# Patches loaded once, weight splits moved on GpSimd, the hidden product kept in PSUM: a two-layer vision tower on one core

**Profiler page.** How to read it: one execution, slowest core, us unless ns; L and a number is a source line. 1 busy time by engine, 2 the same in 40 slices (tenths; PEclk the granted TensorE clock), 3 DMA queues, 4 the chain that set the end, 5 groups by cost and what they waited for, 6 DMA issues and landing times. The chain is left out here.

```text
span 550.4 us, 8356 instructions
## 1 busy us (share of the span) xinstructions
PE 404.3 (73%) x2525; PEld 272.2 (49%) x2554; DVE 405.5 (74%) x860; ACT 206.4 (37%) x467; POOL 255.3 (46%) x183
## 2 busy tenths in 40 slices
PE   0756963857767764299955998788996699999880
PEld 0744741544446544156635663348753466666550
DVE  0368589799999976067858447787899988888782
ACT  1541346533653102045522522131452254455440
POOL 0069913555555691712238999761169411111120
PEclk9977786798999895599996799897898899999996
DMA  8985650000000016251115672641573121111003
GB/s 211 292 300 165 219 196 0 2 0 1 1 0 2 0 45 236 73 190 51 51 38 156 206 267 82 238 157 39 158 290 86 34 68 41 34 42 34 25 22 105
DMA packets 26945, 57.18 MB, mean 104 GB/s; under 512 B 4592, under 2 KB 15888, under 8 KB 26640
## 3 DMA queue, kind: packets, MB, share of 16 engines
q1 hardware_dynamic: 16208, 42.07, 22.9%
q10 hardware_dynamic: 8400, 9.89, 6.7%
q0 software_dynamic: 2304, 4.80, 2.7%
HBM read 50.10 MB, written 10.42 MB: 110 GB/s over the span
## 5 line engine op out<-in xcount | busy, mean ns | idle before, releaser
L403 PE MATMUL ps<-big 128*128 (+8 forms) x1381 | 262.7, 328 | 79.3 <-DVE big L1249 32.1
L403 PEld LDWEIGHTS ps<-big 128*128 128x128 bf16 (+4 forms) x1409 | 144.8, 114 | 153.7 <-issue 58.0
L1050 POOL TENSOR_TENSOR big<-big 128x1536 bf16<-128x1536 f32 (+3 forms) x34 | 72.3, 2128 | 45.3 <-DMA big<-in_ex 39.2
L1086 POOL DMA_INDIRECT by_token<-big,tag_to x28 | 28.0, 1001 | 130.1 <-DVE big L1323 88.8
L1105 POOL TENSOR_TENSOR big<-big 128x1152 f32<-128x1152 f32 x23 | 60.4, 2626 | 59.4 <-DVE big L1249 59.4
L944 ACT ACTIVATE big<-ps 128x256 f32<-128x256 f32 x87 | 33.4, 384 | 98.8 <-PE ps L403 78.2
L1249 DVE TENSOR_TENSOR_SCAN big<-big,ps 128x576 f32<-128x576 f32 x48 | 64.9, 1353 | 6.3 <-ACT big L878 0.6
L403 PE MATMUL ps<-big,ident 128*128 128x288 f32 x192 | 55.8, 438 | 1.0 <-DVE big L1282 1.0
L878 ACT ACTIVATE big<-big,negA 128x280 f32<-128x280 f32 x96 | 42.3, 517 | 30.5 <-DVE big L1249 30.5
L921 ACT ACTIVATE big<-ps 128x512 bf16<-128x512 bf16 x87 | 51.9, 597 | 4.4 <-PE ps L616 4.4
L1059 POOL TENSOR_TENSOR big<-land 64x768 bf16<-64x768 f32 (+1 forms) x34 | 44.7, 1316 | 2.8
(11 more groups left out here) (154 smaller groups left out, 432.7 us busy)
## 6 DMA issues: line engine op xcount, KB each, us to landing
big<-in_ex SPq DMA_DIRECT2D x9, 768.0 KB, 4.7
land<-in_ex SPq DMA_DIRECT2D x18, 384.0 KB, 3.1
big<-in_ex SPq DMA_DIRECT2D x9, 576.0 KB, 6.4
big<-in_ex SPq DMA_DIRECT2D x8, 512.0 KB, 4.5
land<-in_ex SPq DMA_DIRECT2D x16, 256.0 KB, 2.7
big<-sorted ACTq DMA_DIRECT2D x31, 129.0 KB, 2.1
big<-in_ex SPq DMA_DIRECT2D x8, 384.0 KB, 5.8
sorted<-in_blank SPq DMA_DIRECT2D x1, 2709.0 KB, 10.7
```

Source lines behind the costliest of these rows:

```text
L403: return nc.tensor.matmul(o_, l, r, start=start, stop=stop)
L1050: link(PV.tensor_tensor(wpair[L][:, e, lo:hi, 0], wf32[L][:, e, lo:hi], wpair[L][:, e, lo:hi, 1], ALU.subtract))
```

**Old kernel.**

| What | Value |
|---|---|
| time, median of 3 runs | 553.59 us |
| the profiled execution: its own time, its span | 552.25 us, 550.4 us |
| TensorE clock granted, mean over the span | 0.882 of full speed |
| busy: PE, DVE, ACT, POOL | 404.3, 405.5, 206.4, 255.3 us |
| DMA moved | 57.18 MB |

**Task.**

```python
xr = patches(x)                                        # [16, 36, 768]
h = rms(einsum('bnd,ed->bne', rms(xr, g_in), W_proj) + b_proj, g_out)
n = layernorm(h)                                       # norm 0
#   scan: state = state * exp(dt * A) + (dt * x) * B;  y_t = sum_s state * C
h = h + scan(n) @ W_out.T
n = layernorm(h)                                       # norm 1
h = h + p_max * (silu(n @ w1[e]) * (n @ w2[e]) @ w3[e])        # e = argmax, hidden 512
n = layernorm(h)                                       # norm 2 ("the third norm")
h = h + attention(n, 12 heads)
n = layernorm(h)                                       # norm 3
f = lambda n, e: silu(min(n @ W1[e], 10)) * clip(n @ W3[e], -10, 10) @ W2[e]   # hidden 768
h = h + f(n, shared) + sum(weight[e] * f(n, e) for e in top2)
```

**Patch.**

1. The patches are loaded only channels first (`xT`); the second copy, tokens first (`xtok`, 1728 KB), goes. The squares for the first RMS norm are now taken by ScalarE from `xT`, summed over its six blocks by VectorE, and over the partitions by TensorE with a column of ones.
2. Of layer 1's splits, expert 0 waits for the first layer norm, experts 1 to 6 are put part by part behind the scan's products, and expert 7 stays behind the sort.
3. In the experts, up is clipped and multiplied in place in PSUM, ScalarE makes the high part from there, and VectorE subtracts from there. A third PSUM bank (7) is used for gate and up, and TensorE waits for `h_split` of the chunk three back instead of SiLU and clip of the chunk two back.
4. Layer 2's splits start after the third norm's output instead of its input. Layer 1's tiles are unrolled on every engine.

```diff
-        xtok = big[0:TP, work_at + PK * T:work_at + PK * T + NT * PD].rearrange("p (n d) -> p n d", n=NT)
+        xsq = big[:, work_at + PK * T:work_at + 2 * PK * T].rearrange("p (k t) -> p k t", k=PK)
+        xsum = big[:, work_at + 2 * PK * T:work_at + 2 * PK * T + T]
+        ones = sb("ones", [P, 1])
...
+        def hidden_bank(chunks, q, c):
+            return (0, 1, 7)[c if chunks == 3 else q % 3]
...  TensorE: embedding
+            def token_squares(n):
+                pe.wait_ge(sem("x2_sum"), n + 1)
+                for i in range(n * (NT // 2), (n + 1) * (NT // 2)):
+                    last = mm(ps[0:TP, 6 + n, i:i + 1], xsum[:, i * TP:(i + 1) * TP], ones[:, :], True, True)
+                last.then_inc(sem("x2_mm"), 1)
...
                 last.then_inc(sem("tok_mm"), 1)
+                if i % 3 == 1:
+                    token_squares(i // 3)
...  TensorE: gate_up
+                    if isinstance(n, int) and q == 2:
+                        pe.wait_ge(sem(f"slots{L}"), 1)
+                    if not isinstance(n, int) or q >= 3:
+                        pe.wait_ge(sem(f"h_split{L}"), q - 2)
-                    ge(pe, sem(f"silu_done{L}"), q - 1)
-                    ge(pe, sem(f"up_done{L}"), q - 1)
-                    o_ = ps[:, r, 0:2 * CHUNK]
+                    o_ = ps[:, hidden_bank(CH, q, c), 0:2 * CHUNK]
...  ScalarE: embedding
-            load(xtok, "xtok")
...
-            act.wait_ge(sem("ld_xtok"), 16)
-            for i in range(NT):
-                link(nc.scalar.activation(junk[:, i % 2, :], xtok[:, i, :], ACT.Square,
-                                          accum_out=ssq[:, 0, i:i + 1]), 1 if i < NT - 1 else 0)
-            rsqrt(ssq[:, 1, :], ssq[:, 0, :], lnv[:], 1.0 / PD).then_inc(sem("r_in"), 1)
+            for n in range(2):
+                act.wait_ge(sem(f"ld_xT{n}"), 16)
+                nc.scalar.activation(xsq[:, :, n * TH:(n + 1) * TH], xT[:, :, n * TH:(n + 1) * TH],
+                                     ACT.Square).then_inc(sem("x2_made"), 1)
+            for n in range(2):
+                act.wait_ge(sem("x2_mm"), n + 1)
+                m = slice(n * (NT // 2), (n + 1) * (NT // 2))
+                rsqrt(ssq[:, 1, m], ps[0:TP, 6 + n, m], lnv[:, m], 1.0 / PD).then_inc(sem("r_in"), 1)
...  ScalarE: experts
-                        ge(act, sem(f"h_split{L}"), q - 1)
-                        nc.scalar.activation(t.gs[:, r, :], ps[:, r, 0:CHUNK], ACT.Silu).then_inc(sem(f"silu_done{L}"), 1)
+                        if not isinstance(n, int) or q >= 2:
+                            act.wait_ge(sem(f"h_made{L}"), q - 1)
+                        nc.scalar.activation(t.gs[:, r, :], hidden[:, 0:CHUNK], ACT.Silu).then_inc(sem(f"silu_done{L}"), 1)
...
+                        act.wait_ge(sem(f"h_made{L}"), q + 1)
+                        if not isinstance(n, int) or q >= 2:
+                            act.wait_ge(sem(f"th_mm{L}"), q - 1)
+                        nc.scalar.activation(t.hb[:, r, 0, :], hidden[:, CHUNK:2 * CHUNK],
+                                             ACT.Copy).then_inc(sem(f"h_high{L}"), 1)
...  GpSimd
-            split(0, 0)
             pool.wait_ge(sem("tok_mm"), NT)
...
-            for e in range(1, SPLIT_EARLY):
-                split(0, e)
+            pool.wait_ge(sem("ln_xn"), NT)
+            split(0, 0)
             for u in range(UNITS - 1):
...
                 PV.tensor_tensor(w, w, Cb[:, q * QUAD:(q + 1) * QUAD, :], ALU.mult).then_inc(sem("prod_done"), 1)
-            for e in range(SPLIT_EARLY, SPLIT_MID):
-                split(0, e)
+                pool.wait_ge(sem("prod_done"), u + 1)
+                split(0, 1 + u // 4, [u % 4])
+            split(0, SPLIT_MID - 1, [3])
             sort(0)
...
-            pool.wait_ge(sem("h_new"), 3 * NT)
+            pool.wait_ge(sem("ln_xn"), 3 * NT)
             for e in range(SPLIT_ATTN):
                 split(1, e)
...  VectorE: embedding
-            dve.wait_ge(sem("r_in"), 1)
+            for n in range(2):
+                dve.wait_ge(sem("x2_made"), n + 1)
+                V.tensor_reduce(xsum[:, n * TH:(n + 1) * TH], xsq[:, :, n * TH:(n + 1) * TH].rearrange("p k t -> p t k"),
+                                AX_X, ALU.add).then_inc(sem("x2_sum"), 1)
...
             def embed(i):
                 dve.wait_ge(sem("tok_mm"), i + 1)
+                dve.wait_ge(sem("r_in"), i // (NT // 2) + 1)
...  VectorE: experts
-                            V.tensor_scalar(t.up[:, r, :], up_ps, LIMIT, -LIMIT, ALU.min,
+                            V.tensor_scalar(up_ps, up_ps, LIMIT, -LIMIT, ALU.min,
                                             ALU.max).then_inc(sem(f"up_done{L}"), 1)
...
-                            V.scalar_tensor_tensor(t.hf[:, r, :], t.gs[:, r, :], SILU_LIMIT, t.up[:, r, :], ALU.min,
+                            V.scalar_tensor_tensor(up_ps, t.gs[:, r, :], SILU_LIMIT, up_ps, ALU.min,
                                                    ALU.mult).then_inc(sem(f"h_made{L}"), 1)
...
-                            V.tensor_tensor(t.hf[:, r, :], up_ps, t.gs[:, r, :], ALU.mult).then_inc(sem(f"up_done{L}"), 1)
-                        ge(dve, sem(f"th_mm{L}"), q - 1)
-                        V.tensor_copy(t.hb[:, r, 0, :], t.hf[:, r, :]).then_inc(sem(f"h_high{L}"), 1)
+                            V.tensor_tensor(up_ps, up_ps, t.gs[:, r, :], ALU.mult).then_inc(sem(f"h_made{L}"), 1)
                         dve.wait_ge(sem(f"h_high{L}"), q + 1)
-                        V.tensor_tensor(t.hb[:, r, 1, :], t.hf[:, r, :], t.hb[:, r, 0, :],
+                        V.tensor_tensor(t.hb[:, r, 1, :], up_ps, t.hb[:, r, 0, :],
                                         ALU.subtract).then_inc(sem(f"h_split{L}"), 1)
```

More of the change, by code:

```diff
@@ L301, in sweep @@
             lay = LAYERS[L]
+            if L == 0:
+                for n in range(lay.tiles):
+                    step(n, n % 2)
+                return
             start = lay.start
@@ L419, in transposes @@
                         last.then_inc(sem("ln_tr"), 1)
+            def token_squares(n):
[3 more added lines that the diff above has]
+                last.then_inc(sem("x2_mm"), 1)
+            pe.wait_ge(sem("consts"), 2)
             pe.wait_ge(sem("wg_ready"), 1)
@@ L597, in gate_up @@
                 def gate_up(n, par, c, e):
-                    q, r = CH * n + c, (CH * par + c) % 2
+                    q = CH * n + c
                     if c == 0:
                         ge(pe, sem(f"xT_done{L}"), n + 1)
-                    ge(pe, sem(f"silu_done{L}"), q - 1)
-                    ge(pe, sem(f"up_done{L}"), q - 1)
-                    o_ = ps[:, r, 0:2 * CHUNK]
+                    if isinstance(n, int) and q == 2:
[3 more added lines that the diff above has]
+                    o_ = ps[:, hidden_bank(CH, q, c), 0:2 * CHUNK]
                     for k, (xk, part) in enumerate(split):
@@ L685, in step @@
                             down(q - 3, (CH * par + c + 1) % 2, n - back, (par + back) % 2, (c - 3) % CH, recent[back])
[L687 to L691, removed]
+                sweep(pe, L, step)
                 Q = CH * lay.tiles
@@ L817, in rsqrt @@
                 return nc.scalar.activation(dst, tmp, ACT.Exp, scale=-0.5)
-            act.wait_ge(sem("consts"), 1)
-            act.wait_ge(sem("ld_xtok"), 16)
-            for i in range(NT):
-                link(nc.scalar.activation(junk[:, i % 2, :], xtok[:, i, :], ACT.Square,
-                                          accum_out=ssq[:, 0, i:i + 1]), 1 if i < NT - 1 else 0)
-            rsqrt(ssq[:, 1, :], ssq[:, 0, :], lnv[:], 1.0 / PD).then_inc(sem("r_in"), 1)
+            act.wait_ge(sem("consts"), 2)
+            for n in range(2):
[6 more added lines that the diff above has]
+                rsqrt(ssq[:, 1, m], ps[0:TP, 6 + n, m], lnv[:, m], 1.0 / PD).then_inc(sem("r_in"), 1)
             for i in range(NT):
@@ L941, in step @@
                         q, r = CH * n + c, (CH * par + c) % 2
+                        hidden = ps[:, hidden_bank(CH, q, c)]
                         act.wait_ge(sem(f"gu_mm{L}"), q + 1)
-                        ge(act, sem(f"h_split{L}"), q - 1)
-                        nc.scalar.activation(t.gs[:, r, :], ps[:, r, 0:CHUNK], ACT.Silu).then_inc(sem(f"silu_done{L}"), 1)
+                        if not isinstance(n, int) or q >= 2:
+                            act.wait_ge(sem(f"h_made{L}"), q - 1)
+                        nc.scalar.activation(t.gs[:, r, :], hidden[:, 0:CHUNK], ACT.Silu).then_inc(sem(f"silu_done{L}"), 1)
                         if c == 0 and not (isinstance(n, int) and n == lay.tiles - 1):
@@ L1088, in place @@
                     in_offset=None).then_inc(sem(f"placed{L}_{par}"), 16)
-            split(0, 0)
             pool.wait_ge(sem("tok_mm"), NT)
-            pool.wait_ge(sem("r_in"), 1)
+            pool.wait_ge(sem("r_in"), 2)
             PV.memset(xpad[:, :, :, 0:CONV - 1], 0.0).then_inc(sem("pads_clear"), 1)
```

(19 more changed lines are left out.)

**Effect.** Change in run time: -6.2%.

The changed kernel takes 519.89 us (median of 4 runs, 519.23 to 520.41) where the kernel before took 553.3 us in runs on the same chip: the ratio is 0.9385, with a 95% interval of 0.935 to 0.942. The prediction was 519 us in a range of 508 to 535 us. The profiled execution after has a span of 517.0 us. The lines of code have moved: the norm's output L1177 is now L1207, the scan L1249 is L1279, the product L1105 is L1129, the clip, multiply and low part L1350, L1355 and L1364 are L1380, L1385 and L1390, and the cast L1362 of VectorE is L974 of ScalarE.

What follows compares the result with a forecast made beforehand. VectorE was taken to bound the kernel in several places where GpSimd splits weights beside it. Gains of 3.5, 7, 2.5, 7.5, 11 and 3.5 us, about 35, less 1 us for the scan, gave 519 us, range 508 to 535 us.

Steps and rivals of the forecast that it cites:

- the sum of 34 us: Whole kernel: gains of about 35 us, less 1 us for the scan, giving 519 us.
- the third bank: Experts' later tiles: a third PSUM bank removes TensorE's short waits, 3 to 4 us (3.5 in the sum).
- the product in PSUM: Layer 2's experts: multiply and cast run free of GpSimd, stage at TensorE's pace, 10 to 12 us (11 in the sum).
- The splits slow VectorE: Norm outputs: six operations take 1.79 us alone, 4.85 (first) and 9.32 (third) beside splits; moving returns about 3 and 7.5 us.
- About 7 us in the first norm and the convolution: Layer 1's splits moved away: about 3 us back in the first norm, some 4 us in the convolution.
- 2.5 us after the scan: Stage after the scan: moving the splits gives back 2 to 3 us, 2.5 in the sum.
- The scan is the price: Scan: split parts fill GpSimd's 1.66 us pauses between products, just keeping pace; 1 us off the gain.
- the way to a slower kernel: Scan: split parts slow 24 units from 4.3 to 6 us each, adding 41 us; chance of slower by over 0.5%: 0.04.
- The patches come 5 us earlier: Kernel start: without the second copy, the first matmul, waiting 16.55 us for patches, comes 5 us earlier; 3.5 in the sum.
- 1 to 2 us go back: Before the first norm: the longer path to its factors gives back 1 to 2 us of the earlier start.

**Why the prediction was right.**

The main cause of the 33.4 us is that VectorE's operations are no longer stretched by GpSimd's splits in the places that the change cleared. Beside a split, the norm's output, the convolution's multiply-adds and the experts' multiply and cast, all with their tensors in SBUF, took up to 7 times as long as without one (the cast 2.09 us against 0.29 us, the six operations of a norm's output 9.32 us against 1.79 us). Not every operation on SBUF did: the norm's statistics, one batch_norm_stats of 96x192, took 0.35 us beside a split and 0.35 us without (timeline before, a split running from 31.24 us on):

```profile
31.27 0.35 DVE L1168 BATCH_NORM_STATS2 bn<-h 96x6 f32<-96x192 f32 x1
```

Layer 1's splits moved behind the scan's products are worth 14.7 us (with them put back alone the kernel took 534.62 us, not 519.89), the experts' product in PSUM 9.1 us (528.99 us with it, the two banks and the cast on VectorE put back), and the later start of layer 2's splits 6.1 us (525.98 us). The patches loaded once are a cause of their own, worth 4.5 us (524.43 us with the second copy put back).

The mechanisms were right; that the sum of 34 us came within 1 us of the 33.4 us is in part luck. Three terms were too large by 7.6 us together (the third bank by 3.1, the stretched fourth norm, which had no term, by 3.3, the product in PSUM by 1.2), and the others too small by about 7 us.

*The splits slow VectorE; six operations of a norm's output take 1.79 us alone and up to 9.32 us beside splits.* Right. After the change the first three norms' outputs take 1.8 us each. With the splits put back alone the first takes 6.33 us. The fourth, which was undisturbed before, now takes 5.07 us, because the seventh split runs beside it: the move gave 3.3 us back there, which the prediction did not see. With the splits started earlier the fourth norm was back at 1.79 us.

*About 7 us in the first norm and the convolution, 2.5 us after the scan.* Both a little small: 8.3 and 3.2 us between the same marks of the two traces. Another 1.8 us, from the end of the convolution to the first scan (19.9 us before, 18.0 us after), were not in the sum. They are not the splits': with these put back alone the stretch also took 18.0 us, and in three of the runs whose code is unchanged up to there it took 19.7 us, so that it differs from one execution to the next.

*The scan is the price, 1 us, as GpSimd just keeps pace.* Right in the mechanism, and the price was nothing: the scan's stage was 0.2 us shorter after. GpSimd's busy time in 110 us of it rose from 60.0 to 96.8 us and VectorE's only from 100.79 to 101.43 us (the view by windows: us, then the busy time of each engine with its instructions, granted clock, DMA share and GB/s; before, then after):

```profile
81.00:191.00 110.00, 74.46 (x354) 49.71 (x355) 100.79 (x104) 52.06 (x126) 60.00 (x23) 0.89 0.00 1
```

```profile
67.00:177.00 110.00, 76.51 (x355) 51.19 (x356) 101.43 (x104) 52.05 (x126) 96.80 (x55) 0.88 0.21 72
```

The scan takes 1.35 us in both. It has one input in SBUF and the other in PSUM. That the split parts would slow the scan's operations, to 560 us, was the way to a slower kernel that the prediction named; it did not happen.

*In layer 2's experts, a product in PSUM is free of GpSimd, worth 11 us.* Right, 9.8 us over the first seven tiles. That it is the place of the operands was shown from two sides. With the product in PSUM and the cast given back to VectorE the kernel took 519.19 us, so the cast's move to ScalarE is worth nothing. With the product back in SBUF and the last two experts' splits left out (their tiles then use another expert's weights) it took 517.98 us, so two banks and VectorE's longer list cost nothing either, unless GpSimd splits beside them. The product in SBUF with three banks and the splits in place was not run. With two banks VectorE was busy for 47.6 of the 49.9 us of the first seven tiles, and a third bank takes no work off it; so the bank can hardly have won the 9.8 us.

The Trainium skill, "SBUF — State Buffer", section "Who interferes with whom", has the rule: VectorE shares a pair of SBUF ports with GpSimd; an instruction with two SBUF inputs meets GpSimd's reads, one in a two-port mode (copies, casts and tensor_scalar can be) meets GpSimd too, and one with at most one SBUF input outside those modes does not. The rows here agree: the multiply took 2.70 us with both inputs in SBUF and 0.43 us with one in PSUM, the cast 2.09 us from SBUF and 0.42 us from PSUM, each beside a split.

*The third bank takes away 3 to 4 us of TensorE's waits in the later tiles.* This is the term that was mis-sized: the stretch from the seventh tile to the end gave 0.4 us (105.7 us before, 105.3 us after), and with two banks put back it took 105.9 us. The waits view had put TensorE's pauses there down to VectorE's clip, which frees a bank. After the change, with three banks, the pauses are still there and are put down to another operation (before, then after, 62 us of the later tiles: engine and line, waited for, us in total, times, longest):

```profile
PE ps L403 <- DVE big L1350: 3.1, 4, 0.8
```

```profile
PE ps L413 <- DVE big L1390: 2.9, 4, 0.8
```

TensorE is busy for 57.3 us of these 62 before and 57.6 us after. The pause comes once in two tiles, which is one round of the loop, ahead of the same matmuls (0.7 to 0.8 us in both). In both traces the operation that it is put down to belongs to a younger chunk than the one whose bank is wanted. Before, the wanted clip had ended at 474.1 us, and TensorE stood still from 475.6 to 476.3 us; after, the wanted low part had ended at 440.1 us, and it stood still from 442.0 to 442.7 us (the wanted operation, TensorE's last work and its next, before and then after):

```profile
473.69 0.42 DVE L1350 TENSOR_SCALAR big<-ps 128x256 f32<-128x256 f32 x1
474.92 0.67 PE L403 MATMUL ps<-big 128*128 x6
476.32 1.28 PE L403 MATMUL ps<-big 128*128 x4 [0.73 <-DVE big L1350]
```

```profile
439.70 0.42 DVE L1390 TENSOR_TENSOR big<-ps,big 128x256 bf16<-128x256 f32 x1 [0.45 <-ACT big L974]
441.33 0.67 PE L413 MATMUL ps<-big 128*128 x6
442.74 1.28 PE L413 MATMUL ps<-big 128*128 x5 [0.73 <-DVE big L1390]
```

So the bank was free, and a third could not help. What is left, as far as the code shows, is the loop's own work on registers, in which TensorE reads the experts of the next tiles; no run isolated that.

*The patches come 5 us earlier, and 1 to 2 us go back.* The net was right, 3.8 us in the traces (3.2 to 4.9 us over the five executions that share this code) and 4.5 us by undoing it alone, from two terms that were both too small: the first matmul came 7.7 us earlier and 3.9 us went back. ScalarE takes its instructions in order, and the factors of the second half of the tokens stand ahead of the first tokens' norms; VectorE sits idle for it (the timeline after; in brackets the idle time before and what ended it):

```profile
22.51 0.26 ACT L833 ACTIVATE lnv<-ps,eps 96x3 f32<-96x3 f32 x1 [5.86 <-PE ps L413]
```

```profile
23.95 0.41 DVE L1189 SCALAR_TENSOR_TENSOR h<-h,ssq,gout 96x192 f32<-96x192 f32 x1 [6.42 <-ACT ssq L834]
```

The sums that the second factors need were ready at 16.6 us; their products stand behind the fifth tile in TensorE's order.

**What to carry to other kernels.**

When GpSimd does elementwise work in SBUF, place it beside stages in which VectorE's operations have an operand in PSUM, or leave VectorE's intermediate in PSUM where GpSimd must run; here the first was worth 14.7 us and the second 9.1 us, while moving the same operation to another engine was worth nothing. Moved work keeps its neighbours only until everything behind it has moved too: look up what the moved splits now run beside (here the fourth norm, 3.3 us). A wait that the profile puts down to one engine is worth its size only if it shortens when that engine's part is taken away: look whether the event that the code waits for had not long come (here it had, by 1.5 us or more). A pause that recurs once per loop round, whatever releases it, may be the loop's own. A sum that comes out right can hide terms that cancel.

**What was not expected of the hardware.**

A stretched norm costs TensorE's clock as well. While VectorE's six operations take 9.3 us, TensorE gets its transposes two at a time, with 0.4 to 1.2 us of idle time between. The same 32 matmuls, put there to keep it busy, stand ahead of the norm in all three kernels compared here. The attention's 48 projection matmuls (as the trace counts them) that follow start at a granted clock of 0.50, which is the lower of the two levels, 1.2 GHz, and take 14.82 us before the change and 15.09 us with layer 2's splits started at the norm's input; after the change the granted clock there is 0.89 on average, most of it at the upper level, 2.4 GHz, and they take 11.88 us. The views by windows of the stretch right behind the norm, and the timelines of the 48 matmuls, before:

```profile
304.50:309.00 4.50, 4.40 (x11) 3.26 (x12) 0.56 (x2) 0.65 (x1) 4.41 (x2) 0.50 0.79 277
```

```profile
302.14 0.55 PE L416 MATMUL ps<-ident,xn 96*96 96x96 f32 x2 [1.09 <-DVE xn L1177]
...
304.95 14.82 PE L403 MATMUL ps<-xnT,big 96*128 96x288 f32 x48
```

after:

```profile
279.70:284.00 4.30, 3.97 (x29) 3.54 (x28) 0.01 (x1) 1.19 (x2) 4.14 (x2) 0.89 0.23 73
```

```profile
281.18 1.16 PE L426 MATMUL ps<-ident,xn 96*96 96x96 f32 x12
282.67 11.88 PE L413 MATMUL ps<-xnT,big 96*128 96x288 f32 x48 [0.33 <-ACT xnT L860]
```

That is 3 us on top of the 7.5 us of the norm itself, of which about 1.5 to 2 us are left at the attention's end (1.5 us before the change, 2.1 us with the splits started earlier). The matmuls beside the convolution had a lower clock too: a granted clock of 0.65 before (39 to 62 us), 0.66 with layer 1's splits put back, and 0.82 after (32 to 50 us). What that was worth there no run isolates.
